# Maxima matmuls of a projection pass in six groups in place of eight

## The diff under test

The sixteen pairs of matmuls of a chunk are issued in six groups of 3, 3, 2, 3, 2 and 3, in the middle of the products 1, 4 and 5 and behind the products 2, 6 and 7. Before, two came behind each of the products 1 to 6, two in the middle of product 7, and two behind it. VectorE takes the maxima in the same order as before, but the low parts of the products stand at other places between them: behind 0, 3, 4, 6, 8, 10, 12 and 14 maxima, where they stood behind 0, 2, 4, 6, 8, 10, 12 and 16. The pairs from 13 on use a bank pair one earlier in the ring, and the count of `ap_used` starts at 3. The matmuls and the operations of VectorE are the same ones and as many.

```diff
--- before.py
+++ after.py
@@ -67,19 +67,19 @@
 ORDER = (("K", 0), ("K", 1), ("V", 0), ("K", 2), ("V", 1), ("K", 3), ("V", 2), ("V", 3))
 
 
-def approx_slots(x):
-
-    if x == 0:
-        return ()
-    if x == PRODUCTS - 1:
-        return tuple((PAIRS - 1, qt) for qt in range(QT))
-    p, half = (x - 1) // 2, (x - 1) % 2
-    return (p, 2 * half), (p, 2 * half + 1)
-
-
-def approx_index(x):
-
-    return sum(len(approx_slots(y)) for y in range(x))
+MAXIMA = {3: (0, 3), 6: (3, 6), 9: (6, 8), 11: (8, 11), 14: (11, 13), 16: (13, 16)}
+LOW_AFTER = (0, 3, 4, 6, 8, 10, 12, 14)
+
+
+def maxima_bank(j):
+
+    return (j if j < 13 else j - 1) % 3
+
+
+def maxima_last(j):
+
+    same = [i for i in range(j) if maxima_bank(i) == maxima_bank(j)]
+    return same[-1] if same else j - 3
 
 
 def build(nc, x_t, ctx_t, wq1, w1, w2, wo_a, bo, wq_b, wdown, wkup, wvup, wo_b,
@@ -524,23 +524,21 @@
 
             def chunk(c, terms):
                 for x in range(PRODUCTS):
-                    slots, at = approx_slots(x), approx_index(x)
 
                     def between(half):
 
-                        for y, (p, qt) in enumerate(slots):
-                            if half != (1 if len(slots) == 2 else y // 2):
-                                continue
-                            j = at + y
+                        for j in range(*MAXIMA.get(2 * x + 1 + half, (0, 0))):
+                            p, qt = j // QT, j % QT
                             if j == 0:
                                 pe.wait_ge(act_group, PAIRS)
                                 pe.wait_ge(dve_group, PAIRS)
                             if qt == 0:
                                 pe.wait_ge(kv_hi, PRODUCTS * c + ORDER.index(("K", p)) + KV + 1)
-                            pe.wait_ge(ap_used, APPROX * c + (j - 1 if j >= 3 else 1))
+                            pe.wait_ge(ap_used, APPROX * c + maxima_last(j) + 4)
                             for a in range(2):
                                 rows = slice(a * DH, (a + 1) * DH)
-                                last = mm(SP[j % 3][:, a, :], QD[rows, 2 * p + a, qt * P:(qt + 1) * P], KH[rows, p, :], start=True, stop=True)
+                                last = mm(SP[maxima_bank(j)][:, a, :], QD[rows, 2 * p + a, qt * P:(qt + 1) * P], KH[rows, p, :],
+                                          start=True, stop=True)
                             last.then_inc(ap_ready, 1)
 
                     product(x, PRODUCTS * c + x, terms, between)
@@ -1227,7 +1225,7 @@
             nc.vector.memset(spare[:, 10:11], 0.0).then_inc(ln_table, 1)
             nc.vector.memset(spare[:, 5:6], 0.0).then_inc(kv_hi, KV)
             nc.vector.memset(spare[:, 11:12], 0.0).then_inc(kv_lo, KV)
-            nc.vector.memset(spare[:, 12:13], 0.0).then_inc(ap_used, 1)
+            nc.vector.memset(spare[:, 12:13], 0.0).then_inc(ap_used, 3)
             for p in range(PAIRS):
                 nc.vector.memset(spare[:, 16 + p:17 + p], 0.0).then_inc(k_out[p], 64)
                 nc.vector.memset(spare[:, 20 + p:21 + p], 0.0).then_inc(v_out[p], 16)
@@ -1288,20 +1286,27 @@
                        VS[:, :, p, 0, :], ALU.subtract).then_inc(kv_lo, 1)
 
             def chunk(c):
+                def maximum(j):
+                    p, qt = j // QT, j % QT
+                    dve.wait_ge(ap_ready, APPROX * c + j + 1)
+                    at = slice(c, c + 1) if isinstance(c, int) else bass.ds(c, 1)
+                    nc.vector.tensor_reduce(CMX[:, 2 * p:2 * p + 2, qt, at].rearrange("p h c -> p (h c)"), SP[maxima_bank(j)][:],
+                                            AX_X, ALU.max).then_inc(ap_used, 1)
+
+                done = 0
                 for x in range(PRODUCTS):
-                    for y, (p, qt) in enumerate(approx_slots(x)):
-                        j = approx_index(x) + y
-                        dve.wait_ge(ap_ready, APPROX * c + j + 1)
-                        at = slice(c, c + 1) if isinstance(c, int) else bass.ds(c, 1)
-                        nc.vector.tensor_reduce(CMX[:, 2 * p:2 * p + 2, qt, at].rearrange("p h c -> p (h c)"), SP[j % 3][:],
-                                                AX_X, ALU.max).then_inc(ap_used, 1)
+                    for j in range(done, LOW_AFTER[x]):
+                        maximum(j)
+                    done = LOW_AFTER[x]
                     product_lo(x, c)
+                for j in range(done, APPROX):
+                    maximum(j)
 
             with dve.Fori(0, CCHUNKS) as c:
                 chunk(c)
             chunk(CCHUNKS)
 
-            dve.wait_ge(ap_used, APPROX * CHUNKS + 1)
+            dve.wait_ge(ap_used, APPROX * CHUNKS + 3)
             nc.vector.tensor_reduce(MX[:, :, :, 0], CMX[:], AX_X, ALU.max).then_inc(mx_ready, 1)
             for y in (2, 3):
                 dve.wait_ge(mrow_ready, y + 1)
```

## What the kernel has to compute

```python
def _L0_xattn_ref(x1, x2, Wq1, Wk1, Wv1, Wk2, Wv2, Wo, bo):
    ...
    q1 = split_heads(x1 @ Wq1, N1)
    k1 = split_heads(x1 @ Wk1, N1)
    v1 = split_heads(x1 @ Wv1, N1)
    k2 = split_heads(x2 @ Wk2, N2)
    v2 = split_heads(x2 @ Wv2, N2)
    k = jnp.concatenate([k1, k2], axis=1)
    v = jnp.concatenate([v1, v2], axis=1)
    sim = jnp.einsum('bihd,bjhd->bhij', q1.astype(jnp.float32), k.astype(jnp.float32)) * scale
    attn = jax.nn.softmax(sim, axis=-1)
    out = jnp.einsum('bhij,bjhd->bihd', attn, v)
    out = out.reshape(B, N1, h * d)
    return out @ Wo + bo
...
    x = x + _L0_xattn_ref(_layernorm(x, axis=-1), ctx_1024, ...)
```

## Baseline

| what | before |
| --- | --- |
| median of 3 runs | 1750.19 us (1742.44 to 1754.92) |
| the profiled execution | 1741.04 us, its span 1739.2 us |
| TensorE (PE) matmuls busy in the span | 1677.2 us, 96% |
| VectorE (DVE) busy | 1287.7 us, 74% |
| ScalarE (ACT) busy | 912.3 us, 52% |
| share of the chain that ended last at L519, the products | 21% |
| L1296, the maxima on VectorE | 272 of them, 318.9 us, 1220 ns each |
| stretch from 400 to 480 us: PE, DVE busy | 78.49 us, 61.45 us |
| granted clock of TensorE in that stretch | 1.00 |

### Its profile

The page is one execution under the profiler, slowest core; times in us unless marked ns, Lnnn a source line. Parts: engine busy times, 40 slices in busy tenths (PEclk is TensorE's granted clock), DMA queues, the critical chain, the costliest instruction groups (busy, mean ns, idle before and its releaser), DMA issues.

```text
span 1739.2 us, 24257 instructions
## 1 busy us (share of the span) xinstructions
PE 1677.2 (96%) x6924; PEld 1151.2 (66%) x6924; DVE 1287.7 (74%) x1440; ACT 912.3 (52%) x1126; POOL 618.9 (36%) x495
## 2 busy tenths in 40 slices
PE   7999999999998999999999999998999999999997
PEld 4666666666664767676777777654646778658686
DVE  4787877787886999999999999926857631387412
ACT  5222222222212999999999999814735533346332
POOL 3111111111100666666666666600142224441242
PEclk8999999999998999999999999989999999998999
DMA  5777777767655565555555555300032032120021
GB/s 193 172 176 176 173 176 177 176 175 177 161 135 154 158 186 157 184 180 164 178 167 174 160 166 163 112 1 3 1 141 74 1 127 91 57 73 1 24 104 43
DMA packets 162651, 222.24 MB, mean 128 GB/s; under 512 B 14560, under 2 KB 84576, under 8 KB 161824
## 3 DMA queue, kind: packets, MB, share of 16 engines
q1 hardware_dynamic: 162592, 221.48, 44.2%
HBM read 144.74 MB, written 72.35 MB: 125 GB/s over the span
## 4 chain that ended last, share of the span: by engine, by line
PE 80%; DVE 11%; issue 6%; ACT 2%; DVEq 0%; POOL 0%; ACTq 0%; POOLq 0%
PE banks L519 21%; PE banks L949 7%; PE banks L590 7%; PE banks L578 6%; PE banks L591 6%; PE banks L579 5%; PE banks L543 5%; PE banks L930 3%; PE banks L664 3%; DVE p_lo_ring L1320 2%; PE banks L791 2%; PE banks L810 2%; DVE cross_max L1296 2%; DVE den_pairs L1329 2%; PE banks L490 1%
## 5 line engine op out<-in xcount | busy, mean ns | idle before, releaser
L1296 DVE TENSOR_REDUCE cross_max<-banks 128x1024 f32 (+1 forms) x272 | 318.9, 1220 | 102.6 <-PE banks L543 102.6
L1320 DVE TENSOR_TENSOR p_lo_ring<-banks,p_hi_ring 128x1024 fp32r<-128x1024 f32 x272 | 330.9, 1217 | 4.7 <-ACT banks L1037 4.2
L1036 ACT ACTIVATE p_hi_ring<-banks 128x1024 fp32r<-128x1024 f32 x272 | 279.3, 1027 | 40.4 <-PE banks L579 36.7
L1037 ACT ACTIVATE banks<-banks 128x1024 f32<-128x1024 f32 x272 | 277.8, 1021 | 0.0
L590 PE MATMUL banks<-p_hi_ring,v_ring 128*128 128x512 f32 x544 | 230.2, 423 | 5.9 <-DVE p_lo_ring L1320 5.8
L578 PE MATMUL banks<-q_hi_twice,k_ring 128*128 128x512 f32 x544 | 228.7, 420 | 1.6 <-issue 1.6
L1640 POOL TENSOR_TENSOR den_last<-den_last,p_lo_ring 128x512 f32<-128x512 f32 x128 | 166.3, 1299 | 155.6 <-DVE p_lo_ring L1320 155.0
L579 PE MATMUL banks<-q_lo_shift,k_one_ring 65*128 65x512 f32 x544 | 217.5, 400 | 0.0
L1612 POOL TENSOR_TENSOR ctx_lo<-probs,ctx_hi 128x512 fp32r<-128x512 f32 x64 | 82.6, 1293 | 372.4 <-ACT ctx_hi L970 372.4
L591 PE MATMUL banks<-p_lo_ring,v_ring 128*128 128x512 f32 x544 | 214.2, 394 | 0.0
L1637 POOL TENSOR_TENSOR den_last<-den_last,p_hi_ring 128x512 f32<-128x512 f32 x128 | 165.6, 1294 | 21.1 <-ACT p_hi_ring L1036 5.1
(11 more groups left out here) (240 smaller groups left out, 2942.7 us busy)
## 6 DMA issues: line engine op xcount, KB each, us to landing
k_kept<-probs_hi_lo SPq DMA_DIRECT2D x272, 128.0 KB, 2.3
v_kept<-out_acc SPq DMA_DIRECT2D x68, 512.0 KB, 3.4
k_ring<-k_kept SPq DMA_DIRECT2D x136, 256.0 KB, 3.0
v_ring<-v_kept SPq DMA_DIRECT2D x136, 256.0 KB, 2.7
k_one_ring<-k_kept SPq DMA_DIRECT2D x136, 128.0 KB, 3.3
ffn_ring<-wffn SPq DMA_DIRECT2D x22, 768.0 KB, 4.3
probs<-ctx_t SPq DMA_DIRECT2D x64, 256.0 KB, 4.3
w_qkv_then_out<-wqkv SPq DMA_DIRECT2D x2, 3072.0 KB, 10.3
```

Of the source, the lines that this page charges most:

```text
L1036: nc.scalar.activation(PHR[:, k, :, :], SP[k][:], ACT.Exp, scale=SCALE_A).then_inc(e_hi, 1)
L1037: nc.scalar.activation(SP[k][:], SP[k][:], ACT.Exp, scale=SCALE_A).then_inc(e_done, 1)
L1296: nc.vector.tensor_reduce(CMX[:, 2 * p:2 * p + 2, qt, at].rearrange("p h c -> p (h c)"), SP[j % 3][:], AX_X, ALU.max).then_inc(ap_used, 1)
L1320: tt(PLR[:, k, :, :], SP[k][:], PHR[:, k, :, :], ALU.subtract).then_inc(pl_done, 1)
```

## Measured

New time over old: 0.986, so faster.

The changed kernel takes 1723.01 us (median of 4 runs, 1711.62 to 1730.58), the kernel before 1752.26 us beside it (4 runs, 1742.44 to 1754.92). The ratio is 0.986, 95% interval 0.982 to 0.990.

What follows compares the result with a forecast made beforehand. TensorE was taken to set the first pass's pace; 0.80 us for two groups and about 0.8 for the seam wait made 1.4 to 1.6 a chunk, times 16. 1750 - 24 = 1726 us, range 1716 to 1738.

Steps and rivals of the forecast that it cites:

- The step that a group costs 0.40 us whatever it holds: First pass, TensorE: going into and out of a group costs 0.40 us; two groups fewer save 0.80 us a chunk.
- The step that the last product's low part made TensorE wait about 0.8 us a chunk: Seam of two chunks: taking the low part after one or two maxima removes a wait of about 0.8 us.
- The sum of 1.4 to 1.6 us a chunk: First pass: gain a chunk from fewer groups and no seam wait; times 16 chunks, 22 to 26 us.
- The two terms: First-pass chunk: 0.80 us saved by two groups fewer, and the missing 0.84 us placed at the seam.
- a reserve of up to 0.2 us: Last group of a chunk: TensorE waits at most some 0.2 us, as its first pair reuses the preceding pair's bank.
- The step on the seventeenth chunk: Seventeenth chunk, with four passes a product: VectorE is the limit and nothing is won.
- The way to the other side: Groups of three wait for VectorE at three of six groups: chunk 1.9 us longer, about 1780 us; slower by over 1%: 0.04.

Runs made afterwards that it cites:

- second comparison: The changed kernel run again, nothing altered, against 19 runs of the kernel before: 1721.03 us against 1745.51, ratio 0.990 (0.983 to 0.997).

## Review

### Why the prediction was right

Forecast were 1726 us and a gain of 24; measured were 1723 and 29, and 24.5 in the second comparison. The main cause of the outcome is shown. In the first pass TensorE is the limit, and its sixteen chunks of context became 27.3 us shorter (1.71 each, 29.91 to 28.20 us) by two things that hang together: two groups of maxima fewer between the projection's products, and the wait at the seam of two chunks gone. With the seam's wait taken out alone the kernel took 12.4 us less (29.22 us a chunk), with the six groups alone 8.6 us less (29.29), with both 24.5 less, all against the same runs of the kernel before. From one seam to the next the two things are worth about the same: 0.90 us for the wait (29.94 to 29.04) and 0.91 for two groups fewer (29.04 to 28.13, 0.45 a group), both at the seams where TensorE's loop does not turn back.

- The step that a group costs 0.40 us whatever it holds, because TensorE has to go into it and out of it, was right in that the price is fixed, and a little small in its size. With fourteen groups, half a product and a group took 2.02 us with one pair and 2.25 with two, so a pair costs 0.23, and twelve further passes 2.72; that leaves 0.43 for the group as such. That kernel was 64 us slower than the changed one, although its maxima were spread most evenly; 0.59 us a chunk of that was another wait, for a bank, and the rest the groups. The Trainium skill, in "TensorEngine Tiling (Array Packing)", section "Key Properties", says that a change of the tiling mode drains the engine. By that rule a group costs at both ends and not by its length. The trace agrees: the projection's matmuls use 128 rows and the maxima's 64, and at both ends of each group the weight load stands idle for 0.35 to 0.37 us. From one product to the next, where bank and weights change but not the rows, four passes still start 0.90 us apart (433.04 to 433.94). No run made the groups of matmuls of 128 rows, so that it is the rows is not shown; that each stay costs is.
- The step that the last product's low part made TensorE wait about 0.8 us a chunk, and that the new order takes this away, was right: with the low part moved alone the distance of two seams went from 29.94 to 29.04 us where the loop does not turn back, 0.90 less. Where it does, 29.41 us are left: the wait had hidden the turn of TensorE's loop, a cost that the prediction did not have, and it came out when the wait was gone (the way from the last group into the next chunk was 1.08 us at one seam and 0.71 at the next).
- The sum of 1.4 to 1.6 us a chunk was low: it was 1.71 over the sixteen chunks and 1.77 from seam to seam. The two terms were 0.80 us for two groups and 0.84 for the wait, and they measured 0.91 and 0.90. The groups came out small because four passes had been reckoned at 0.93 us, a distance that is read close behind a group; farther from one they start 0.90 to 0.91 us apart (433.04 to 433.94), so that the product was put a little too high, at 2.78 us where 2.72 was measured, and the group too low. The sum also held a reserve of up to 0.2 us for a wait at the last group, which reuses the bank pair of the pair before; the trace shows 0.03 us more idle time there than at an ordinary change. The loop's turn costs little in the changed kernel: 1.03 us from the last group into the next chunk with it (430.11 to 431.14), 0.91 without (402.00 to 402.91), and periods of 28.21 and 28.13 us. A little luck was in the number too: the seventeenth chunk, below, gave the right amount by a wrong reason.
- The parts are not independent. The seam alone won 11.0 us over sixteen chunks and the groups alone 9.8, together 20.8; both won 27.3. The group of three at the end makes the seam's wait longer if VectorE keeps the old order, 1.1 us in place of 0.8. And with eight groups the loop's turn takes back 0.37 us at every second seam once the wait is gone, in the changed kernel only 0.08.
- The step on the seventeenth chunk gave the right amount, nothing, by a wrong reason. I said that VectorE is its limit. It is TensorE: for the four passes of a product there the trace holds eight matmuls, and they and the way into the next group take 3.63 us (516.38 to 520.01 below), 0.45 each, where a pass of the other chunks takes 0.23. The stretch from its first product to its last group takes 33.7 us (487.3 to the end of that group at 520.98), 34.6 before (517.0 to 551.59), so fewer groups saved 0.9 us there as well. But behind the last group VectorE now has three maxima and a low part to do, where it had two and a low part, and TensorE has to wait for them before it can go on (from the start of the last group until VectorE comes to the next step, 520.01 to 524.67 us after and 550.86 to 554.26 before). The timeline of TensorE at the end of the pass, after, and then before:

```profile
516.38 3.70 PE L519 MATMUL banks<-w_kv_whole,y_res 128*128 128x512 f32 x8
520.01 0.97 PE L540 MATMUL banks<-probs_hi_lo,q_hi_twice 64*128 64x512 f32 x6
525.45 0.80 PE L562 MATMUL banks<-ident_r,shift_cols 128*2 128x128 f32 x6 [4.46 <-DVE shift_cols L1310]
```

```profile
548.94 1.98 PE L519 MATMUL banks<-w_kv_whole,y_res 128*128 128x512 f32 x4
550.86 0.73 PE L543 MATMUL banks<-probs_hi_lo,q_hi_twice 64*128 64x512 f32 x4
555.02 1.27 PE L564 MATMUL banks<-ident_r,shift_cols 128*2 128x128 f32 x17 [3.44 <-DVE shift_cols L1305]
```

The idle time is 4.46 us against 3.44, 1.0 more, which eats the 0.9.

- The way to the other side, that groups of three wait for VectorE because all three bank pairs have to be empty, did not come about. VectorE is busy 252.25 us of 300 (84%, forecast 85%) and keeps up, because its maxima stand between low parts in just the order in which the banks come up. How narrow it is shows in the kernel of fourteen groups, where one pair came half a product too early for its bank and cost 0.59 us in each chunk.

### What to carry to other kernels

Where one engine sets the pace, count not only its work but how often it changes from one kind of work to another: matmuls of another shape between those of the main stream have a fixed price for each stay, 0.43 to 0.45 us here, so put them into as few groups as the free banks allow. Then follow the other engine through one period and place what the pacing engine waits for ahead of what only has to be done some time. The two belong together, since larger groups lengthen the queue in front of a result that is wanted soon, and a change that does one of them alone shows less than its share.

### What the runs showed of the hardware

- At the seams where TensorE's loop over two chunks turns back, the way from the last group of two pairs into the next product is 0.37 us longer, and 0.12 after the group of three. In the kernel before, where the engine has to wait anyway, this costs nothing, and in the kernel of fourteen groups it does not show at all (0.66 to 0.67 us at every seam). What decides it was not tried. A wait that is taken away can bring such a cost to light.
- The two matmuls of a pair, 64 rows each, run together: 4 last 0.73 us, 6 last 0.96, so a further pair costs 0.23 us, as one pass of 128 rows does.
- After the same idle time of 4.46 and 4.47 us before the second pass, the granted clock fell in both executions of the changed kernel, but not for as long: from 531 to 540 us it was 0.50 in the one, while in the other it was 0.50 from 528.5 to 531.5 and 1.00 from 533 to 542. These are the two levels 1.2 and 2.4 GHz, and in the stretches of 9 us the passes were 0.43 us apart in the one and 0.23 in the other. Behind the second pass, from 1105 to 1700 us, it was 0.91 and 0.96; from the pass to the end it took 629.1 and 609.4 us, and the spans are 1728.8 and 1708.9 us. A single profiled execution is therefore no measure of a gain of 1.5%; the period of a chunk, at a granted clock of 1.00 in both, repeats (28.20 and 28.22 us in the mean of sixteen chunks).
